# Attention layer on eight cores: scores as three fp32r products, keys kept in natural order, the head factor in the exponential's scale, and an output projection in two row tiles

## The chip, the cores and the metric

The kernel runs on all 8 cores of one Trainium2 chip. Each core computes 256 of the 2048 rows of the result, with all of the input and the weights to itself; no core talks to another. The metric is the time of the slowest core in microseconds (us).

## The reference, cut to what matters

One post-norm block: attention with 16 heads of 64 on x (2048 x 128), then a linear layer with the signs of a weight.

```python
q, k, v = split(x @ qkv_w.T)                    # 16 heads of 64
q, k = rope(q), rope(k)                         # halves of a head: t1*c - t2*s, t1*s + t2*c
scores = einsum('bhqd,bhkd->bhqk', q, k) / 8
kb = -p * log1p(a * abs(pos_k - pos_q))         # p and a: one number for each head
out = softmax(scores + kb) @ v
x = layernorm(x + out @ out_w.T)
x = layernorm(x + x @ sign(weight).T)
```

## The kernel before, in words

Work is cut into 16 units: `u = 2 * pair + qt`, a pair of heads (t = 0, 1) and one of two tiles of 128 queries. Each engine runs its own list in order, and semaphores join them. The loop `for u in range(UNITS + 3)` stands in every engine's block.

- TensorE, unit u: `score(u, 0)` (keys 0 to 1023), the projections of `work[u]`, `project_out(u - 3)`, `score(u, 1)` (keys 1024 to 2047), `times_v(u - 2)`. `unit_jobs` (L69) puts Q and four K projections of a pair in units 0, 1, 2, 4, 6, 8 and 10, and four V jobs in each odd unit; units 12 and 14 have neither. The scores of a half fill the four banks of `sc_ps`, so the next half waits until VectorE has read both heads (`biased`). A score product contracts over 64 rows; t = 0 uses rows 0 to 63 and t = 1 rows 64 to 127 (L337).
- VectorE, unit u: `bias(u, 0, t)` for both heads, `square(u - 1, 0)`, `residual(u - 3)`, `bias(u, 1, t)`, `square(u - 1, 1)`, `invert(u - 1)`; from unit 3 on `copy_bottom(u - 3)` stands ahead. `bias` (L497 to L515) is one custom operation: p times the score, which was divided by p before, plus the logarithm, with the running minimum. It writes 1024 values of `prob` with consecutive results 512 elements (2048 bytes) apart: key 4n + g goes to place 512 g + n, since the DMA below spreads four groups over partitions. `square` (L520) transposes 32 x 32 blocks of 128 x 2048.
- ScalarE, unit u: `copy_top(u - 3)`, in even units `log_distance` of the pair's second half (twice), copies of the projections out of the three banks `pj_ps` (`project_in`), in odd units `log_distance` of the next pair's first half (twice), and `exponential(u, t)` (L653) for both heads, each as soon as the minimum of its own head is there. A projection goes to a bank of `pj_ps` only when the job three before it has been read out (`bank_free`, L184).
- SyncE issues the DMAs. `rotate` copies turned rows of K for the rotary embedding, `move` (L243 to L254) carries a square's transposed blocks to `pT`, four DMAs a head. It waits until `times_v` has used the buffer (`TURNS` is 4 buffers). After the last move it loads the last layer's weight (L267), for which VectorE waits in unit 16, ahead of `copy_bottom(13)` (L560).
- GpSimd does the rotary embedding of pairs 1 to 7: three operations on 128 x 1152 for each half (L291, L292, L295).
- The attention output is copied in two parts: ScalarE takes rows 0 to 63 (`copy_top`, L663) and VectorE rows 64 to 127 (`copy_bottom`, L529) into two tiles whose other halves are zero. `project_out` multiplies each with the full 128 rows of `wo`.

```python
nc.tensor.matmul(sc_ps[:, 2 * t + cc], k[rows, qt, HALF:HEXT], k[rows, half, W * cc:W * cc + W], ...)  # L337
out = prob[c % PROBS].rearrange("p (g n) -> p n g", g=4)[:, 256 * half:256 * half + 256]               # L509
sca.activation(prob[...], prob[...], ACT.Exp, bias=neg_max[...], scale=-1.0, accum_out=row_sum[...])   # L653
```

## Time and profile before

| | |
|---|---|
| median of 3 runs | 312.99 us (311.82 to 313.99) |
| the profiled execution | 316.13 us |
| its span, slowest core (core 1) | 314.2 us |
| spans of the eight cores | 307.6 to 314.2 us |
| mean granted TensorE clock, core 1 | 0.793 |
| busy: TensorE, VectorE, ScalarE, GpSimd | 253.4, 237.5, 159.6, 111.0 us |

A row of the lines view reads: line, engine, operation, output and inputs with their shapes, count, then total busy us and mean ns of one, then the idle time before it and what ended it. A row of the timeline reads: start, duration, engine, line, operation, and in brackets the idle time ahead. The chain of waits is the work that ended last, followed back from the end; its rows read start, duration, what. One float32 matrix product leaves two records (MATMUL) and two weight loads (LDWEIGHTS).

### The profile page before, as it was taken

The page shows a single profiled execution, that of the slowest core. Times are in us where ns is not written, and L with a number is a line of the kernel's source. Part 1 is how long each engine was busy: PE and PEld are TensorE (multiplying, and loading weights), DVE is VectorE, ACT ScalarE, POOL GpSimd, SP SyncE. Part 2 cuts the span into 40 slices and gives each one's busy share as a digit, 9 for nine tenths or more (in the row PEclk, how much of TensorE's full clock was granted, in tenths as well). Part 3 has the DMA queues.
Part 4 walks back from the last instruction along what each step waited for, and adds up shares of the span by engine and source line. Part 5 has one row for each costly group of instructions (what it writes and reads, how often), then busy time and mean ns, then how long its engine had stood idle before and what let it go on. Part 6 is the DMA issues. An engine that isn't in the chain of part 4 may idle for free.

```text
span 314.2 us, 4570 instructions; the slowest of 8 cores (307.6 to 314.2 us)
## 1 busy us (share of the span) xinstructions
PE 253.4 (81%) x1744; PEld 166.7 (53%) x1744; DVE 237.5 (76%) x271; ACT 159.6 (51%) x207; POOL 111.0 (35%) x48
## 2 busy tenths in 40 slices
PE   0499585949999999999999999996999599600771
PEld 0155322713677577567746774774677277500761
DVE  3826915677799899988998998999899989940224
ACT  2164935686567465935684675658167453500021
POOL 0000009999793089119805940883000000000000
PEclk9999877966888888888888888888788668855686
DMA  4595041467976887689768869976757665688000
GB/s 108 160 270 120 0 106 47 102 183 162 208 182 141 212 222 164 144 201 227 185 146 218 206 137 212 215 171 137 184 130 170 141 136 134 136 180 228 1 2 17
DMA packets 24549, 47.47 MB, mean 151 GB/s; under 512 B 3600, under 2 KB 5520, under 8 KB 24208
## 3 DMA queue, kind: packets, MB, share of 16 engines
q1 hardware_dynamic: 24240, 45.87, 62.0%
q10 hardware_dynamic: 288, 1.31, 1.3%
q8 instruction: 14, 0.23, 0.3%
q14 instruction: 7, 0.06, 0.1%
HBM read 5.23 MB, written 0.13 MB: 17 GB/s over the span
## 4 chain that ended last, share of the span: by engine, by line
PE 74%; issue 13%; DVE 5%; DMA 3%; ACT 3%; DVEq 0%; SPq 0%; ACTq 0%
PE sc_ps L337 24%; PE o_ps L353 20%; PE pj_ps L309 11%; PE pj_ps L320 11%; PE pj_ps L365 3%; DVE prob_t L510 3%; PE sc_ps L382 2%; DMA xT_t<-xT 2%; PE pj_ps L318 2%; ACT toe_t L644 1%; DMA prob_t<-positions 1%; PE o_ps L387 1%; ACT L693 0%; DVE rope_t_t L583 0%; DVE neg_max_t L510 0%
## 5 line engine op out<-in xcount | busy, mean ns | idle before, releaser
L653 ACT ACTIVATE prob_t<-prob_t,neg_max_t 128x2048 f32<-128x2048 f32 x32 | 64.1, 2002 | 60.5 <-DVE neg_max_t L510 60.5
L337 PE MATMUL sc_ps<-raw_t 64*128 64x512 f32 x256 | 81.0, 759 | 15.9 <-DVE neg_max_t L510 9.2
L510 DVE CUSTOM_DVE_ANT_0 prob_t<-sc_ps,toe_t,neg_max_h_t 128x1024 f32<-128x1024 f32 x32 | 65.7, 2130 | 24.5 <-PE sc_ps L337 15.6
L353 PEld LDWEIGHTS o_ps<-pT_t,v_t 128*64 128x64 f32 x1024 | 67.4, 158 | 15.3 <-issue 15.1
L520 DVE STREAM_TRANSPOSE prob_t<-prob_t 128x2048 f32<-128x2048 f32 x32 | 73.8, 2309 | 0.0
L291 POOL TENSOR_TENSOR raw_t<-raw_t,rope_t_t 128x1152 f32<-128x1152 f32 x14 | 37.1, 2647 | 101.9 <-DMA rot_t<-raw_t 101.9
L353 PE MATMUL o_ps<-pT_t,v_t 128*64 128x128 f32 x1024 | 71.8, 309 | 0.8 <-issue 0.8
L510 DVE CUSTOM_DVE_ANT_0 prob_t<-sc_ps,toe_t,p_all_t 128x1024 f32<-128x1024 f32 x32 | 62.5, 2027 | 8.2 <-PE sc_ps L337 7.1
L337 PEld LDWEIGHTS sc_ps<-raw_t 64*128 64x128 f32 x256 | 28.3, 226 | 44.0 <-issue 42.0
L644 ACT ACTIVATE toe_t<-dist_t,a_all_t 128x1152 f32<-128x1152 f32 x32 | 38.1, 1244 | 0.0
L309 PEld LDWEIGHTS pj_ps<-wvT_t,xT_t 128*128 128x128 f32 x256 | 34.4, 220 | 7.0 <-issue 7.0
L295 POOL TENSOR_TENSOR raw_t<-raw_t,rot_t 128x1152 f32<-128x1152 f32 x14 | 37.0, 2642 | 1.1
L292 POOL TENSOR_TENSOR rot_t<-rot_t,rope_t_t 128x1152 f32<-128x1152 f32 x14 | 37.0, 2642 | 0.0
L309 PE MATMUL pj_ps<-wvT_t,xT_t 128*128 128x128 f32 x256 | 35.9, 308 | 0.0
L320 PE MATMUL pj_ps<-xT_t,wk_t 128*128 128x512 f32 x56 | 32.1, 727 | 3.4 <-ACT wvT_t L615 3.4
L621 ACT ACTIVATE v_t<-pj_ps 128x512 f32<-128x512 f32 x32 | 19.1, 597 | 23.6 <-PE pj_ps L309 23.6
L365 PE MATMUL pj_ps<-wo_t,o_sum_t 128*128 128x128 f32 x64 | 12.2, 322 | 21.3 <-issue 20.3
L635 ACT ACTIVATE raw_t<-pj_ps 128x512 f32<-128x512 f32 x32 | 19.0, 595 | 17.7 <-PE pj_ps L320 17.7
L365 PEld LDWEIGHTS pj_ps<-wo_t,o_sum_t 128*128 128x128 f32 x64 | 10.6, 229 | 26.4 <-issue 22.9
L320 PEld LDWEIGHTS pj_ps<-xT_t,wk_t 128*128 128x128 f32 x56 | 13.0, 234 | 18.2 <-issue 8.1
L663 ACT ACTIVATE o_sum_t<-o_ps 64x128 f32<-64x128 f32 x16 | 4.1, 255 | 30.0 <-PE o_ps L353 30.0
L320 PE MATMUL pj_ps<-xT_t,prob_t 128*128 128x512 f32 x16 | 9.2, 726 | 12.2 <-DMA xT_t<-xT 12.2
(67 smaller groups left out, 110.5 us busy)
## 6 DMA issues: line engine op xcount, KB each, us to landing
pT_t<-prob_t SPq DMA_DIRECT2D x128, 256.0 KB, 4.5
rot_t<-raw_t SPq DMA_DIRECT2D x56, 144.0 KB, 3.4
dist_t<-distances SPq DMA_DIRECT2D x1, 1088.0 KB, 8.3
xT_t<-xT ACTq DMA_DIRECT2D x1, 1024.0 KB, 6.8
pT_t<-wv SPq DMA_DIRECT2D x1, 512.0 KB, 10.3
wk_t<-wkT SPq DMA_DIRECT2D x1, 512.0 KB, 10.8
wq_t<-wqT SPq DMA_DIRECT2D x1, 512.0 KB, 11.1
wo_t<-wo SPq DMA_DIRECT2D x2, 256.0 KB, 11.9
```

The lines of the kernel that those rows point to most:

```text
L291: nc.gpsimd.tensor_tensor(r, r, cos_t[:, half], ALU.mult).then_inc(rope_step, 1)
L292: nc.gpsimd.tensor_tensor(t, t, sin_t[:, half], ALU.mult).then_inc(rope_step, 1)
L295: nc.gpsimd.tensor_tensor(r, r, t, ALU.add).then_inc(k_turned, 1)
L309: mm = nc.tensor.matmul(bank[:, P * j:P * j + P], xT[:, P * b:P * b + P], wvT[:, cols], start=True, stop=True)
L320: mm = nc.tensor.matmul(bank, w, xT[:, W * job[2]:W * job[2] + W], start=True, stop=True)
L337: mm = nc.tensor.matmul(sc_ps[:, 2 * t + cc], k[rows, qt, HALF:HEXT], k[rows, half, W * cc:W * cc + W], start=True, stop=True)
L353: mm = nc.tensor.matmul(o_ps[D * t:D * t + D, 0:P], v[:, pair % VBUFS, b, D * t:D * t + D], pT[(2 * u + t) % TURNS][:, :, b, :], start=(b ...
L365: mm = nc.tensor.matmul(bank[:, DM * t:DM * t + DM], o_sum[u % 2][:, t], wo[:, u // 2, :], start=True, stop=True)
L510: vec.tensor_tensor_reduce(out, sc_ps[:, 2 * t:2 * t + 2].rearrange("p a b -> p (a b)").rearrange(keys, g=4), toe[:, 2 * half + t][:, P * ...
L520: vec.transpose(prob[c % PROBS], prob[c % PROBS]).then_inc(squares, 1)
L644: sca.activation(toe[:, 2 * half + t], dist[:, HALF * (1 - half):HALF * (1 - half) + TOE], ACT.Ln, scale=a_all[:, h:h + 1], bias=1.0).then ...
L653: sca.activation(prob[c % PROBS], prob[c % PROBS], ACT.Exp, bias=neg_max[:, c % 4:c % 4 + 1], scale=-1.0, accum_out=row_sum[:, u % RING, t ...
```

## The change

The scores use operands of type float32r. K (and Q beside it) is rounded by ScalarE (`round_turned`) to `khi`, and GpSimd computes the rest `klo = k - khi` (for pair 0 VectorE does). A score is the sum of khi x khi, khi x klo and klo x khi in one bank. Keys stay in natural order in `prob`; in exchange `xT` is laid out as [128, 16, 32, 4], so that the K projection reads every fourth element and V reads a block in one piece. `bias` writes contiguously and has no factor p; the minimum is multiplied by p in a small operation (`scale_minimum`), and the exponential scales by -p and waits for it. ScalarE alone copies the attention output (`copy_output`), `project_out` contracts over 64 rows for each head into a bank of its own, and the zeroing of the tiles goes. `TURNS` is 3, `rot` has three buffers.

```diff
-TURNS = 4
+TURNS = 3
...
+def unit_rounds():
+    early = {u: [] for u in range(UNITS)}
+    late = {u: [] for u in range(UNITS)}
+    early[1].append((1, 0))
+    late[1].append((1, 1))
+    for pair in range(2, NPAIR):
+        for half in range(2):
+            early[2 * pair - 2 + half].append((pair, half))
+    return early, late
...
-                jobs.append(("O", u - 3))
+                jobs += [("O", u - 3, t) for t in range(2)]
...
+            nc.gpsimd.tensor_copy(xT[:], xT_first.rearrange("p (g j k) -> p j k g", g=4, k=32)).then_inc(xT_laid, 1)
...
+            def low(pair, half):
+                b = pair % KBUFS
+                pool.wait_ge(k_hi_done, rounded(pair, half))
+                nc.gpsimd.tensor_tensor(klo[b][:, half], raw[b][:, half], khi[b][:, half].bitcast(F32),
+                                        ALU.subtract).then_inc(k_lo_done, 1)
...
+                turn(pair, 0)
+                add(pair, 0)
+                turn(pair, 1)
+                low(pair, 0)
+                add(pair, 1)
+                low(pair, 1)
...
-                        mm = nc.tensor.matmul(bank, w, xT[:, W * job[2]:W * job[2] + W], start=True, stop=True)
+                        keys = (xT[:, :, :, job[2]].rearrange("p j k -> p (j k)") if pair
+                                else xT_first[:, W * job[2]:W * job[2] + W])
+                        mm = nc.tensor.matmul(bank, w, keys, start=True, stop=True)
...
-                    for t in range(2):
-                        rows = slice(D * t, D * t + D)
-                        mm = nc.tensor.matmul(sc_ps[:, 2 * t + cc], k[rows, qt, HALF:HEXT],
-                                              k[rows, half, W * cc:W * cc + W], start=True, stop=True)
+                    for n, (qp, kp) in enumerate(((khi, khi), (khi, klo), (klo, khi))):
+                        for t in range(2):
+                            rows = slice(D * t, D * t + D)
+                            mm = nc.tensor.matmul(sc_ps[:, 2 * t + cc], qp[b][rows, qt, HALF:HEXT],
+                                                  kp[b][rows, half, W * cc:W * cc + W], start=(n == 0), stop=(n == 2))
...
                 for t in range(2):
-                    mm = nc.tensor.matmul(bank[:, DM * t:DM * t + DM], o_sum[u % 2][:, t], wo[:, u // 2, :],
+                    bank_free(pe, ("O", u, t))
+                for t in range(2):
+                    rows = slice(D * t, D * t + D)
+                    mm = nc.tensor.matmul(bank_of(("O", u, t))[:, 0:DM], o_sum[u % 2][rows, :], wo[rows, u // 2, :],
                                           start=True, stop=True)
...
-                keys = "p (n g) -> p n g"
-                out = prob[c % PROBS].rearrange("p (g n) -> p n g", g=4)[:, 256 * half:256 * half + 256]
-                vec.tensor_tensor_reduce(out,
-                                         sc_ps[:, 2 * t:2 * t + 2].rearrange("p a b -> p (a b)").rearrange(keys, g=4),
-                                         toe[:, 2 * half + t][:, P * qt:P * qt + HALF][:, ::-1].rearrange(keys, g=4),
-                                         p_all[:, 2 * pair + t:2 * pair + t + 1],
+                vec.tensor_tensor_reduce(prob[c % PROBS][:, HALF * half:HALF * half + HALF],
+                                         sc_ps[:, 2 * t:2 * t + 2].rearrange("p a b -> p (a b)"),
+                                         toe[:, 2 * half + t][:, P * qt:P * qt + HALF][:, ::-1],
+                                         1.0,
...
+            def scale_minimum(u):
+                pair, first = u // 2, 2 * u % 4
+                dve.wait_ge(biased, 4 * u + 4)
+                vec.tensor_tensor(shift[:, first:first + 2], neg_max[:, first:first + 2], p_all[:, 2 * pair:2 * pair + 2],
+                                  ALU.mult).then_inc(shifted, 1)
...
-                act.wait_ge(biased, 4 * u + 2 + t + 1)
+                act.wait_ge(shifted, u + 1)
...
-                sca.activation(prob[c % PROBS], prob[c % PROBS], ACT.Exp, bias=neg_max[:, c % 4:c % 4 + 1], scale=-1.0,
+                sca.activation(prob[c % PROBS], prob[c % PROBS], ACT.Exp, bias=shift[:, c % 4:c % 4 + 1],
+                               scale=p_neg[:, 2 * (u // 2) + t:2 * (u // 2) + t + 1],
...
+            def copy_output(u):
+                act.wait_ge(pv_done, u + 1)
+                if u >= 2:
+                    act.wait_ge(out_done, u - 1)
+                sca.activation(o_sum[u % 2][:], o_ps[:, 0:P], ACT.Copy).then_inc(o_out, 1)
+
+            def round_turned(pair, half):
+                b = pair % KBUFS
+                if pair:
+                    act.wait_ge(k_turned, turned(pair, half))
+                else:
+                    act.wait_ge(first_added, half + 1)
+                sca.activation(khi[b][:, half], raw[b][:, half], ACT.Copy).then_inc(k_hi_done, 1)
...
+                    for pair, half in early_rounds[u]:
+                        round_turned(pair, half)
                     for t in range(2):
                         exponential(u, t)
+                    for pair, half in late_rounds[u]:
+                        round_turned(pair, half)
```

At the start ScalarE now does: round (0, 0), the two copies of turned V weights, the table load, two logarithms, round (0, 1), two logarithms; before, it did the table load, four logarithms and then the two copies. VectorE has `low(0)` and `low(1)` more. Pair 0 still reads x contiguously.

## Rows read from the trace of the kernel before

**Rows 1.** The page, chain that ended last: shares of the span by engine.

```profile
PE 74%; issue 13%; DVE 5%; DMA 3%; ACT 3%; DVEq 0%; SPq 0%; ACTq 0%
```

**Rows 2.** The page, busy time of each engine.

```profile
PE 253.4 (81%) x1744; PEld 166.7 (53%) x1744; DVE 237.5 (76%) x271; ACT 159.6 (51%) x207; POOL 111.0 (35%) x48
```

**Rows 3.** Chain of waits, in order of time, 156 to 186 us (units 8 and 9).

```profile
156.74 2.38 PE sc_ps L337 x8
...
159.87 4.20 PE pj_ps L320 x8
164.07 0.53 PE pj_ps L365 x4
164.60 2.32 PE sc_ps L337 x8
166.92 4.36 PE o_ps L353 x64
...
171.33 2.39 PE sc_ps L337 x8
...
185.42 2.38 PE sc_ps L337 x8
```

**Rows 4.** Groups of instructions by line.

```profile
L337 PE MATMUL sc_ps<-raw_t 64*128 64x512 f32 x256 | 81.0, 759 | 15.9 <-DVE neg_max_t L510 9.2 <-DVE neg_max_h_t L510 6.5
L520 DVE STREAM_TRANSPOSE prob_t<-prob_t 128x2048 f32<-128x2048 f32 x32 | 73.8, 2309 | 0.0
...
L510 DVE CUSTOM_DVE_ANT_0 prob_t<-sc_ps,toe_t,neg_max_h_t 128x1024 f32<-128x1024 f32 x32 | 65.7, 2130 | 24.5 <-PE sc_ps L337 15.6 <-issue 8.9
L653 ACT ACTIVATE prob_t<-prob_t,neg_max_t 128x2048 f32<-128x2048 f32 x32 | 64.1, 2002 | 60.5 <-DVE neg_max_t L510 60.5
L510 DVE CUSTOM_DVE_ANT_0 prob_t<-sc_ps,toe_t,p_all_t 128x1024 f32<-128x1024 f32 x32 | 62.5, 2027 | 8.2 <-PE sc_ps L337 7.1 <-issue 0.3
...
L487 DVE TENSOR_TENSOR raw_t<-raw_t,rope_t_t 128x1152 f32<-128x1152 f32 x2 | 2.7, 1358 | 0.3
...
L479 DVE COPY rope_t_t<-sc_ps 128x1024 f32<-128x1024 f32 x2 | 2.5, 1225 | 5.8 <-PE sc_ps L382 5.8
```

**Rows 5.** Timeline of ScalarE and a weight load, 154 to 162 us.

```profile
154.59 2.01 ACT L653 ACTIVATE prob_t<-prob_t,neg_max_t 128x2048 f32<-128x2048 f32 x1 [2.15 <-DVE neg_max_t L510]
...
158.62 0.25 ACT L663 ACTIVATE o_sum_t<-o_ps 64x128 f32<-64x128 f32 x1
...
158.78 2.39 ACT L644 ACTIVATE toe_t<-dist_t,a_all_t 128x1152 f32<-128x1152 f32 x2
...
161.07 0.46 ACT L632 ACTIVATE raw_t<-pj_ps,q_scale_t 128x256 f32<-128x256 f32 x1
...
161.58 0.44 PEld L320 LDWEIGHTS pj_ps<-xT_t,wk_t 128*128 128x128 f32 x2 [0.61 <-ACT raw_t L632]
```

**Rows 6.** Chain of waits, 214 to 229 us (unit 12).

```profile
214.12 2.39 PE sc_ps L337 x8
...
220.63 3.71 PE sc_ps L337 x8
...
228.69 2.39 PE sc_ps L337 x8
```

**Rows 7.** Timeline of GpSimd, its first operation of pair 1.

```profile
47.23 2.63 POOL L291 TENSOR_TENSOR raw_t<-raw_t,rope_t_t 128x1152 f32<-128x1152 f32 x1 [45.93 <-DMA rot_t<-raw_t]
```

**Rows 8.** Timeline of the end, 287 to 299 us.

```profile
287.88 0.54 SPq L267 DMA_DIRECT2D rope_t_t<-ffnT  x1
291.16 0.23 DVE L560 TENSOR_SCALAR rope_t_t<-rope_t_t 128x128 f32<-128x128 f32 x1 [12.56 <-DMA rope_t_t<-ffnT]
...
292.40 1.20 PE L365 MATMUL pj_ps<-wo_t,o_sum_t 128*128 128x128 f32 x4 [20.26 <-issue]
...
293.53 5.30 PE L353 MATMUL o_ps<-pT_t,v_t 128*64 128x128 f32 x64
```

**Rows 9.** Source L252, the moves: count, min/median/max of an issue in ns.

```profile
L252 SPq DMA_DIRECT2D pT_t<-prob_t x128: 542/1124/2007, 60.1 to 286.4; - x128
```

More of the change, by code:

```diff
@@ L18 @@
 F32 = mybir.dt.float32
+F32R = mybir.dt.float32r
 ALU = mybir.AluOpType
@@ L99, in layer @@
         sin_t, cos_t = rope_t[:, 0], rope_t[:, 1]
-        raw = [sb(f"raw{b}", [P, 2, HEXT]) for b in range(KBUFS)]
-        rot = [sb(f"rot{b}", [P, 2, HEXT]) for b in range(ROTS)]
         dist = sb("dist", [P, REACH])
@@ L107, in layer @@
         pT = [sb(f"pT{b}", [P, 4, NB, 32]) for b in range(TURNS)]
-        o_sum = [sb(f"o_sum{b}", [P, 2, P]) for b in range(2)]
+        o_sum = [sb(f"o_sum{b}", [P, P]) for b in range(2)]
         y = sb("y", [P, QT, DM])
@@ L195, in projected, with rounded @@
             return order[("K", pair, 2 * half + 1)] + 1 if pair else order[halves0[half][-1]] + 1
+        def rounded(pair, half):
+            return 2 * pair + half + 1
         def turned(pair, half):
@@ L246, in move @@
                 sp.wait_ge(squares, c + 1)
-                if c == 3:
+                if c == TURNS - 1:
                     sp.wait_ge(proj_out, order[("T", 1)] + 1)
@@ L286, in _ @@
             for pair in range(1, NPAIR):
-                for half in range(2):
-                    b = pair % ROTS
-                    r, t = raw[pair % KBUFS][:, half], rot[b][:, half]
-                    pool.wait_ge(rot_in[b][half], 64 * ((pair - 1) // ROTS + 1))
-                    nc.gpsimd.tensor_tensor(r, r, cos_t[:, half], ALU.mult).then_inc(rope_step, 1)
-                    nc.gpsimd.tensor_tensor(t, t, sin_t[:, half], ALU.mult).then_inc(rope_step, 1)
-                    steps[0] += 2
-                    pool.wait_ge(rope_step, steps[0])
-                    nc.gpsimd.tensor_tensor(r, r, t, ALU.add).then_inc(k_turned, 1)
+                turn(pair, 0)
[4 more added lines that the diff above has]
+                low(pair, 1)
         @block.tensor
@@ L324, in score @@
                 pair, qt = u // 2, u % 2
-                k = raw[pair % KBUFS]
+                b = pair % KBUFS
                 if pair:
-                    pe.wait_ge(k_turned, turned(pair, max(qt, half)))
+                    pe.wait_ge(k_lo_done, turned(pair, max(qt, half)))
                 else:
-                    pe.wait_ge(first_added, max(qt, half) + 1)
+                    pe.wait_ge(first_lo, max(qt, half) + 1)
                 if 2 * u + half:
@@ L489, in turn, with add, low @@
                 steps[dve_step] += 2
+            def add(half):
                 dve.wait_ge(dve_step, steps[dve_step])
-                vec.tensor_tensor(r, r, t, ALU.add).then_inc(first_added, 1)
-            for half in range(2):
-                move_cos(half)
-                turn(half)
+                vec.tensor_tensor(raw[0][:, half], raw[0][:, half], rot[0][:, half], ALU.add).then_inc(first_added, 1)
+            def low(half):
+                dve.wait_ge(k_hi_done, half + 1)
+                vec.tensor_tensor(klo[0][:, half], raw[0][:, half], khi[0][:, half].bitcast(F32),
+                                  ALU.subtract).then_inc(first_lo, 1)
+            move_cos(0)
+            turn(0)
+            add(0)
+            move_cos(1)
+            low(0)
+            turn(1)
+            add(1)
+            low(1)
             def bias(u, half, t):
@@ L575, in _ @@
                     bias(u, 1, t)
+                scale_minimum(u)
                 if u:
@@ L692, in _ @@
             move_sin(1)
+            round_turned(0, 0)
+            for job in values_turned:
+                project_in(job)
             sca.preload_act_table_set("natural_log_exp_and_others")
@@ L695, in _ @@
             act.wait_ge(params, 1)
-            for half in range(2):
-                for t in range(2):
-                    log_distance(0, half, t)
-            for job in values_turned:
-                project_in(job)
+            for t in range(2):
+                log_distance(0, 0, t)
+            round_turned(0, 1)
+            for t in range(2):
+                log_distance(0, 1, t)
             for u in range(UNITS + 3):
                 if u >= 3:
-                    copy_top(u - 3)
+                    copy_output(u - 3)
                 if u % 2 == 0 and 2 <= u < UNITS:
```

102 lines of the change are left out of this document (53 added, 49 removed).

## The prediction

> **What bounds the kernel now.** I read the busy times first, then the chain that ended last, then the chain in order of time for one pair of units, then the groups, and the timeline around each wait. TensorE is busy 253.4 of 314.2 us and VectorE 237.5 [rows 2]; 74% of the chain is TensorE [rows 1]. In units 8 and 9 the chain is TensorE without a gap: scores 2.38, four K projections 4.20, output projection 0.53, scores 2.32, times_v 4.36, and then the next scores [rows 3]. The reader is to see that the pair of units takes 28.68 us (156.74 to 185.42), 14.59 with K and 14.09 with V. VectorE is close behind: four bias operations (2.03 and 2.13 us) and two squares of 2.31 are 12.9 us of a unit [rows 4], and with the small operations it has some 14. So a gain needs both engines. In units 12 and 14, which project neither K nor Q, VectorE leads: unit 12 takes 14.57 us although TensorE has some 10 us of work, its second scores wait for bias and then run slowly (3.71 instead of 2.32) [rows 3, 6]. At the end everything waits for a small load that stands behind all moves in SyncE's queue: it is issued at 287.88, and VectorE, TensorE and the last two times_v follow it [rows 8].
>
> **Scores.** Eight K records in sequence take 4.20 us, 0.525 each; the eight score records take 2.32, because the two heads run side by side: four slots of 0.525 and 0.22 of filling [rows 3]. A record of 512 columns is thus two cycles a column at a granted clock of about 0.8 of 2.4 GHz, and a float32 product has two records, four cycles a column. A float32r product is not in the trace. Its bounds are one cycle a column (0.263 us) and the record that is nearest (0.525), and that its two heads still run side by side is taken over. I take one cycle: the change writes out as three products of rounded parts what float32 does in four, so one product of unsplit operands should be one of the four. Then a half has 2 x 3 slots of 0.263, 1.58, and 0.22: 1.80 instead of 2.32, 1.05 us less in a unit. At the other end it is 3.37, 2.1 us more in a unit.
> The Trainium skill (FP8 and Floating Point Precision, "TensorE Precision Notes") has true FP32 as four passes and reduced FP32 as a 4-byte read that is truncated; by that rule it would be one of four, and the trace agrees on the four.
>
> **Bias.** VectorE's other operations have one pace: a copy of 1024 from PSUM takes 1225 ns, a two-input operation on 1152 takes 1358 [rows 4]. Bias has 1024 columns and takes 2027, 0.78 ns a column more; what sets it apart is the write with a step of 2048 bytes. Bounds: 1.23 us (all of it is the step) and 2.03 (it is the operation itself or the backward read of `toe`, which stay). I take 1.23, a gain of 0.8 to 0.9 for each of 64, 3.4 us a unit. `copy_bottom` (0.29) goes, `scale_minimum` (0.15, as the small reads) comes. VectorE then has some 10.7 us a unit, and is no longer the bound.
> The Trainium skill (Vector Engine (DVE) Microarchitecture Reference, "Measured stream behaviour on trn2") states 1.71 ns a column where the destination hops every element and 1.05 where it does not. By that the bias would fall to about 1.2 us, an estimate from that page; the trace agrees, with 2.03 us now.
>
> **Exponentials and what is queued behind them.** Both now wait for both minima. Behind them in ScalarE's list stand the copy of the output, two logarithms and the copies of Q and K, which free the banks for the third K projection. From the end of scores (u - 1, 1): two biases and the small operation end at 2.8. From rows 5 the list then takes 4.03 (two exponentials, 154.59 to 158.62), 0.16, 2.29 and 0.46, so the bank of Q is free at 9.8. TensorE reaches the third K at 4.36 + 1.80 + 0.75 (Q, 159.12 to 159.87) + 2 x 1.05 = 9.0 [rows 3]. So it waits 0.8 us there in each unit with K, and with the passing of semaphores I count 1.0; the 0.61 it waits there now [rows 5] ran beside a product and stands in no sum. The roundings of K (some 1.25 us each, by the logarithm of the same 1152 columns, 2.39 for two [rows 5]) stand ahead of the exponentials, at a time when ScalarE waits 2.15 us for the minimum anyway.
>
> **Steady pairs.** Unit with K: 14.59 - 1.05 - 0.1 (output projection on 64 rows a head, bounds 0 to 0.26) + 1.0 = 14.4. Unit with V: 14.09 - 1.05 - 0.1 = 12.9. A pair: 27.3 instead of 28.7, 1.4 less; units 4 to 11 are four pairs: -5.6.
>
> **K's strided read.** The moving operand steps by 16 bytes. No such read is in the trace; bounds: nothing, and the 0.78 ns a column of bias's write. Paid once in each of eight records of 512 columns that is 3.2 us a pair (4.20 to 7.4), paid twice, since a column is two cycles, 6.4. Of it 1.0 hides in the new wait for the bank of Q, as TensorE comes there later. I take 1.2 us a pair, nearer to nothing because a record here wants a column only every 1.03 ns: 0.2 x 7 pairs = +1.5.
>
> **Start.** VectorE has two more operations of 1.36 [rows 4] and waits for a rounding before each; the first bias comes some 5 us later. But the copies of turned V weights now stand ahead of the logarithms, so the projections of pair 1 start sooner, and TensorE was what the second half waited for. Net to unit 1: +0.5. GpSimd has 8 operations of 2.65 for a pair instead of 6, 21.2 us against 27.3 of TensorE; it starts at 47.2 [rows 7] and is behind in units 2 and 3: the scores of unit 2 come 0.5 late, the exponentials of unit 2 some 3 late, one V copy 1.3. Against this stand the shorter scores and biases of units 1 to 3. Sum up to unit 4: -0.5. The copy of x by GpSimd runs at 12 to 20 us and is wanted at 35: nothing.
>
> **Units 12 to 15.** Unit 12: scores 1.8, two biases to 4.5, square and residual to 7.5, two biases to 10.1, the last of times_v and the next scores at 11.7: 2.9 less than 14.57 [rows 6], the same for 14, with less time at half clock counted as nothing. Units 13 and 15: -1.15 each. Sum -8.1.
>
> **End.** `copy_output` no longer stands behind the load, so times_v(14), 5.30 us [rows 8], runs ahead of it. But with `TURNS` 3 the last head's move waits for times_v(14). Its blocks land at about 282.5, times_v(14) ends at 287.8, four issues (0.54 to 1.12 each [rows 9]) follow, and the load is issued at 290 to 292.5 instead of 287.88. So -5.9 + 3.3 = -2.6.
>
> **Sum.** -5.6 + 1.5 - 0.5 - 8.1 - 2.6 = -15.3, from the profiled execution's 316.13 (span 314.2 and 1.9 around it) to 300.8. The profiled one was 3.1 above the median; from 313.0 it is 297.7.
>
> **Rivals.**
> 1. K's strided read is dear (slower). Its place is the K projections of pairs 1 to 7. Once per record: 3.2 a pair, 2.0 of it more than forecast, 7 x 1.9 = +13: 310.5. Twice per record: 6.4, 5.1 more than forecast, +36: 333. It decides above 3.4 us a pair, K at 1.8 times its time. For it: bias's 2.03 against 1.23. Against: that is another engine, and a write. [...]
> 2. A float32r product costs a whole record (0.525). Then +1.57 a half over the forecast, 32 halves, 50 us, of which 8 hide in the waits named: 339. For it: no float32 record is cheaper. Against: the four cycles above.
> 3. The change does not do what it says on VectorE: bias stays at 2.0. Then the exponentials start 1.7 us later in the frame above, the bank of Q is free at 11.5, the unit with K takes 15.9 and V 14; pairs +1.0, units 12 to 15 unchanged, end -2.6: about 314.
> 4. ScalarE and GpSimd fall further behind than counted (ScalarE has 22 of 27 us a pair): each K unit 1.5 longer, about 308.
>
> **How the numbers follow.** Forecast 0.50, own range 289 to 304. Rival 1 once 0.15, twice 0.12; rival 2 0.07; rival 3 0.10; rival 4 0.06. The range 287 to 318 leaves out rival 1 twice and rival 2, 0.19. Faster by over 1% (below 309.9; 1% is about what a measurement here tells from no change): 0.50, half of 310.5, most of rival 4: 0.62. Within: half of 310.5 and most of 314: 0.15. Slower: 0.12 + 0.07 + a part of 314: 0.23.
>
> **What would show it.** Right: score groups of 12 records in about 1.8 us; bias at 1.2 to 1.3; K records at 0.53 to 0.6 pitch; a weight load of the third K waiting for ScalarE about 1 us; times_v(14) ahead of the last load. Wrong: K records above 0.9, score halves above 2.4, bias at 2.0, ScalarE waiting for GpSimd beyond unit 3.

## The result, and the profile after

The changed kernel takes 326.86 us (median of 4 runs, 325.67 to 329.56), the kernel before beside it 313.49 (311.82 to 315.90): ratio 1.045, 95% interval 1.033 to 1.057. It is slower by some 4%, where 5% faster was forecast. The profiled execution takes 329.56 us, its span is 327.8 on core 5. In some executions, of either kernel, the cores of one die show a lower granted clock and take longer; ratios here and below leave these out.

The head of the page of the changed kernel, and the shares of its chain:

```profile
PE 247.6 (76%) x1872; PEld 170.3 (52%) x1872; DVE 219.1 (67%) x274; ACT 177.1 (54%) x223; POOL 151.5 (46%) x61
...
PE 47%; issue 20%; DVE 18%; ACT 11%; DMA 2%; SPq 1%; DVEq 0%; ACTq 0%
```

Before, the chain was TensorE for 74% [rows 1]; now it is 47%, and 20% is time in which the next engine waited for nothing that the profile shows. No engine alone is the bound any more: VectorE is 18 us less busy than before, GpSimd 40 us more [rows 2], and the span grew. That is what a chain of waits through several engines looks like.

The groups that answer to those of before [rows 4], from the page:

```profile
L399 PE MATMUL o_ps<-pT_t,v_t 128*64 128x128 f32 x1024 | 72.9, 311 | 17.6 <-issue 17.6
...
L570 DVE CUSTOM_DVE_ANT_0 prob_t<-sc_ps,toe_t,neg_max_h_t 128x1024 f32<-128x1024 f32 x32 | 39.8, 1281 | 29.8 <-PE sc_ps L384 19.0
L366 PE MATMUL pj_ps<-xT_t,wk_t 128*128 128x512 f32 x56 | 52.3, 1081 | 2.8 <-ACT raw_t L689 2.8
...
L570 DVE CUSTOM_DVE_ANT_0 prob_t<-sc_ps,toe_t 128x1024 f32<-128x1024 f32 x32 | 37.7, 1214 | 17.2 <-PE sc_ps L384 10.8
L353 PE MATMUL pj_ps<-wvT_t,xT_t 128*128 128x128 f32 x256 | 32.9, 285 | 10.3 <-ACT v_t L678 10.3
...
L583 DVE TENSOR_TENSOR shift_t<-neg_max_t,p_all_t 128x2 f32<-128x2 f32 x16 | 28.5, 1778 | 1.5
```

Bias fell from 2.03 and 2.13 to 1.21 and 1.28 us, as forecast. Three rows are not as forecast. A K record that steps through `xT` takes 1081 ns in the mean. `scale_minimum`, 256 numbers, takes 1.78 us, more than a whole bias. And the V projections, which ran without such a wait before, wait 10.3 us in all for ScalarE to empty a bank.

Units 9 and 10 in the chain in order of time (start, duration, what), which answer to [rows 3]:

```profile
160.41 1.16 PE pj_ps L353 x8
161.56 0.42 PE pj_ps L411 x4
161.99 1.40 PE sc_ps L384 x12
163.38 2.13 issue
165.51 5.38 PE o_ps L399 x64
170.90 1.60 PE sc_ps L384 x11
172.49 0.63 PE pj_ps L362 x2
173.12 7.20 PE pj_ps L366 x8
180.32 0.42 PE pj_ps L411 x4
180.74 1.41 PE sc_ps L384 x8
...
183.56 1.20 DVE prob_t L570
...
184.87 2.51 DVE shift_t L583
```

A half of the scores takes 1.40 us instead of 2.32. Eight K records take 7.20 instead of 4.20. Behind the second scores of unit 9 TensorE waits 2.13 us, and the times_v that follows takes 5.38 us instead of 4.36. The granted clock tells why that one is long; a window's columns are its start and end, its length, the busy time of each engine, the granted clock, and the DMA share and rate:

```profile
165.60:168.20 2.60, 2.60 (x36) 2.60 (x38) 2.50 (x4) 0.00 (x0) 2.59 (x1) 0.70 0.86 232
168.20:170.80 2.60, 2.60 (x32) 2.45 (x28) 2.33 (x3) 2.51 (x3) 2.60 (x2) 0.64 0.24 64
170.80:172.40 1.60, 1.60 (x14) 1.09 (x12) 0.00 (x0) 1.60 (x2) 1.60 (x2) 1.00 0.15 23
173.00:180.20 7.20, 7.20 (x9) 1.40 (x7) 4.24 (x5) 4.05 (x6) 7.12 (x4) 1.00 0.79 188
182.10:185.70 3.60, 3.60 (x66) 3.43 (x64) 3.32 (x5) 0.00 (x0) 3.60 (x2) 1.00 0.90 211
```

Behind the wait the clock is mostly at its lower level (1.2 GHz, mean 0.64 to 0.70); in the rest of the pair it is 1.00 (2.4 GHz), where the kernel before had 0.81. The same 64 records take 3.71 us at 182.06. So the wait of 2.13 us costs 3.8 here. Not every such wait does. In the same unit TensorE had stood for 1.76 us already, and the clock stayed at 1.00; and with one edit (keys in a row, below) times_v behind a wait of 2.45 us takes 3.71, at granted clock 1.00. The two rows, of the changed kernel and of that variant:

```profile
160.41 1.16 PE L353 MATMUL pj_ps<-wvT_t,xT_t 128*128 128x128 f32 x8 [1.76 <-ACT v_t L678]
```

```profile
184.87 3.71 PE L399 MATMUL o_ps<-pT_t,v_t 128*64 128x128 f32 x64 [2.45 <-issue]
```

Why the small product is slow shows in the timelines of VectorE and of GpSimd (start, duration; the last row is of unit 14, where GpSimd has no work left):

```profile
153.27 2.15 DVE L583 TENSOR_TENSOR shift_t<-neg_max_t,p_all_t 128x2 f32<-128x2 f32 x1
155.34 2.30 DVE L589 STREAM_TRANSPOSE prob_t<-prob_t 128x2048 f32<-128x2048 f32 x1
...
166.02 2.24 DVE L583 TENSOR_TENSOR shift_t<-neg_max_t,p_all_t 128x2 f32<-128x2 f32 x1
...
184.87 2.50 DVE L583 TENSOR_TENSOR shift_t<-neg_max_t,p_all_t 128x2 f32<-128x2 f32 x1
...
271.87 0.16 DVE L583 TENSOR_TENSOR shift_t<-neg_max_t,p_all_t 128x2 f32<-128x2 f32 x1
```

```profile
152.75 2.64 POOL L320 TENSOR_TENSOR raw_t<-raw_t,rot_t 128x1152 f32<-128x1152 f32 x1
165.61 2.63 POOL L325 TENSOR_TENSOR klo_t<-raw_t,khi_t 128x1152 fp32r<-128x1152 f32 x1 [10.22 <-ACT khi_t L727]
...
184.69 2.67 POOL L320 TENSOR_TENSOR raw_t<-raw_t,rot_t 128x1152 f32<-128x1152 f32 x1
```

The product ends at 155.42, 168.26 and 187.37; the GpSimd operation beside it ends at 155.39, 168.24 and 187.36. It waits each time until GpSimd's operation is over. Of the 16 products of the kernel 14 (units 0 to 13) end so, 0.01 to 0.03 us behind a GpSimd operation, and take 0.65 to 2.54 us; the two with GpSimd idle take 0.16. The bias, which reads PSUM and SBUF, does not wait. The Trainium skill (SBUF — State Buffer, "Who interferes with whom") says that a VectorE operation with two inputs in SBUF takes its second through a read interface that GpSimd uses too, and that the lock is exclusive; the trace agrees, with 2.15 to 2.50 us in the three rows above for an operation on two columns.

The spans by stage, from the start of the first scores of units 4, 12 and 15 (before 98.62, 214.12, 258.04; after 107.05, 232.85, 276.56):

| stage | forecast | measured |
|---|---|---|
| to unit 4 | +0.1 | +8.4 |
| units 4 to 11 | -4.8 | +10.3 |
| units 12 to 14 | -7.0 | -0.2 |
| unit 15 to the end | -3.8 | -4.9 |

Forecast here are the prediction's own terms, with 0.2 for K's read in each pair. The sum of the measured ones is the +13.6 of the spans. The whole miss lies ahead of unit 15. In unit 12 TensorE stands 3.12 us ahead of times_v, which then runs at half clock (granted clock 0.54 from 242.60 to 249.10):

```profile
242.55 6.63 PE L399 MATMUL o_ps<-pT_t,v_t 128*64 128x128 f32 x64 [3.12 <-issue]
```

At the end, TensorE, SyncE and VectorE stand so:

```profile
296.86 5.12 PE L399 MATMUL o_ps<-pT_t,v_t 128*64 128x128 f32 x64 [5.25 <-issue]
310.93 0.80 PE L411 MATMUL pj_ps<-wo_t,o_sum_t 64*128 64x128 f32 x4 [8.96 <-DVE y_t L607]
311.66 6.22 PE L399 MATMUL o_ps<-pT_t,v_t 128*64 128x128 f32 x64
```

```profile
306.24 0.53 SPq L293 DMA_DIRECT2D rope_t_t<-ffnT  x1
```

```profile
309.71 0.23 DVE L619 TENSOR_SCALAR rope_t_t<-rope_t_t 128x128 f32<-128x128 f32 x1 [16.30 <-DMA rope_t_t<-ffnT]
```

times_v(14) runs ahead of the load, as forecast, and ends at 301.98; only then do the last head's four moves go, and behind them the load, which VectorE awaits for 16.30 us instead of 12.56 [rows 8].

### The profile page after: what moved, and what is told of

Same layout as the page of the kernel before. It is cut to its first block, busy times and chain, and to the rows that moved or that the text cites. A ratio compares the mean times of both kernels' runs of the same rounds, so it can differ in the third digit from the quotient of the medians.

```text
span 327.8 us, 4844 instructions; the slowest of 8 cores (319.3 to 327.8 us)
## 1 busy us (share of the span) xinstructions
PE 247.6 (76%) x1872; PEld 170.3 (52%) x1872; DVE 219.1 (67%) x274; ACT 177.1 (54%) x223; POOL 151.5 (46%) x61
## 4 chain that ended last, share of the span: by engine, by line
PE 47%; issue 20%; DVE 18%; ACT 11%; DMA 2%; SPq 1%; DVEq 0%; ACTq 0%
PE o_ps L399 12%; PE pj_ps L366 11%; PE sc_ps L384 11%; ACT prob_t L710 6%; DVE shift_t L583 6%; PE pj_ps L353 5%; DVE prob_t L570 4%; PE pj_ps L411 3%; PE sc_ps L428 2%; ACT toe_t L701 1%; DVE prob_t L505 1%; DVE prob_t L507 1%; DMA prob_t<-positions 1%; SPq L278 1%; PE pj_ps L362 1%
## 5 line engine op out<-in xcount | busy, mean ns | idle before, releaser
L710 ACT ACTIVATE prob_t<-prob_t,shift_t,p_neg_t 128x2048 f32<-128x2048 f32 x32 | 66.8, 2089 | 58.8 <-DVE shift_t L583 58.8
L325 POOL TENSOR_TENSOR klo_t<-raw_t,khi_t 128x1152 fp32r<-128x1152 f32 x14 | 37.0, 2641 | 64.7 <-ACT khi_t L727 64.7
L570 DVE CUSTOM_DVE_ANT_0 prob_t<-sc_ps,toe_t,neg_max_h_t 128x1024 f32<-128x1024 f32 x32 | 39.8, 1281 | 29.8 <-PE sc_ps L384 19.0
L366 PE MATMUL pj_ps<-xT_t,wk_t 128*128 128x512 f32 x56 | 52.3, 1081 | 2.8 <-ACT raw_t L689 2.8
L570 DVE CUSTOM_DVE_ANT_0 prob_t<-sc_ps,toe_t 128x1024 f32<-128x1024 f32 x32 | 37.7, 1214 | 17.2 <-PE sc_ps L384 10.8
L353 PE MATMUL pj_ps<-wvT_t,xT_t 128*128 128x128 f32 x256 | 32.9, 285 | 10.3 <-ACT v_t L678 10.3
L384 PE MATMUL sc_ps<-khi_t 64*128 64x512 f32 x128 | 32.1, 493 | 9.8 <-POOL klo_t L325 5.1
L583 DVE TENSOR_TENSOR shift_t<-neg_max_t,p_all_t 128x2 f32<-128x2 f32 x16 | 28.5, 1778 | 1.5
L384 PE MATMUL sc_ps<-klo_t,khi_t 64*128 64x512 f32 x128 | 28.4, 435 | 0.0
L384 PE MATMUL sc_ps<-khi_t,klo_t 64*128 64x512 f32 x128 | 28.3, 433 | 0.0
L607 DVE SCALAR_TENSOR_TENSOR y_t<-pj_ps,inv_sum_t,y_t 128x128 f32<-128x128 f32 x32 | 11.0, 344 | 24.6 <-issue 17.0
L411 PE MATMUL pj_ps<-wo_t,o_sum_t 64*128 64x128 f32 x64 | 9.4, 377 | 19.2 <-ACT o_sum_t L719 10.3
```

The source lines that it names most:

```text
L353: mm = nc.tensor.matmul(bank[:, P * j:P * j + P], xT[:, b].rearrange("p k g -> p (k g)"), wvT[:, cols], start=True, stop=True)
L366: mm = nc.tensor.matmul(bank, w, keys, start=True, stop=True)
L384: mm = nc.tensor.matmul(sc_ps[:, 2 * t + cc], qp[b][rows, qt, HALF:HEXT], kp[b][rows, half, W * cc:W * cc + W], start=(n == 0), stop=(n == 2))
L570: vec.tensor_tensor_reduce(prob[c % PROBS][:, HALF * half:HALF * half + HALF], sc_ps[:, 2 * t:2 * t + 2].rearrange("p a b -> p (a b)"), to ...
L583: vec.tensor_tensor(shift[:, first:first + 2], neg_max[:, first:first + 2], p_all[:, 2 * pair:2 * pair + 2], ALU.mult).then_inc(shifted, 1)
L710: sca.activation(prob[c % PROBS], prob[c % PROBS], ACT.Exp, bias=shift[:, c % 4:c % 4 + 1], scale=p_neg[:, 2 * (u // 2) + t:2 * (u // 2) + ...
```

## The experiments

Times are medians. "Before" is the kernel before, run on the same chip. Where no ratio stands, too few comparable pairs of runs were left for one, and medians on one chip are compared. The changed kernel itself was not run again on the chips of the experiments; where a variant is set against its 326.86, the ratios to the kernel before (1.045, and the variant's) are the firmer comparison. The code is cut to what matters.

**Two suspects, alone and together** (before 312.67). The first reads p as a scalar operand, with one stream; the second reads `xT` in a row, so that keys reach K in another order (the same work, on keys that no longer fit the bias and V).

```diff
-vec.tensor_tensor(shift[:, first:first + 2], neg_max[:, first:first + 2], p_all[...], ALU.mult)
+for t in range(2):
+    vec.tensor_scalar(shift[:, first + t:first + t + 1], neg_max[:, first + t:first + t + 1], p_all[...], None, ALU.mult)
...
-keys = (xT[:, :, :, job[2]].rearrange("p j k -> p (j k)") if pair
+keys = (xT.rearrange("p j k g -> p (j k g)")[:, W * job[2]:W * job[2] + W] if pair
```

> The changed kernel with one edit: scale_minimum multiplies with two operations of one tensor input each (the factor p as a scalar operand) instead of one with two inputs from SBUF. Theory P (the small product stands still until GpSimd's running operation ends, since both want the second read of SBUF, and behind it the exponentials, the squares and the moves are late): the two take 0.15 to 0.2 us each at any time, the exponentials start 1.6 us earlier on average, the waits for the V copies (1.8) and for the moves (2.1) in odd units shrink, and the time falls by 15 to 25 us, to about 307. Rival Q (the product is slow in itself, or one-input operations wait for GpSimd too): they still take over 1 us each and the time is 327 or more. Rival R (the moves' own length is what ends the odd units): the operation is short but the time falls by under 8 us.

> The changed kernel, but the K projections of pairs 1 to 7 read 512 neighbouring columns of the rearranged x instead of every fourth; they thus project the keys of another order, nothing else changes. Theory S (the read with a step of 16 bytes costs 0.9 us a record instead of 0.43 to 0.53): eight records fall from 7.2 to 3.5 to 4.2 us, units with K are 3 us shorter, seven of them, and the time falls by some 20 us to about 307. Rival (ScalarE is late with the banks anyway, as in the forecast's own sum, so that the shorter products only wait longer for it): the records fall but the time falls by under 8 us.

> The two edits before together (K projects keys of another order here too). If the two costs add: 326.9 - 20 - 20 = about 287. If both hide the same thing, the lateness of ScalarE and of the moves: no better than the better of the two by more than 8 us, about 300.

Measured: one input 313.92 (ratio 1.005, 0.993 to 1.017), keys in a row 313.59 (1.007, 0.994 to 1.021), both 306.16 (0.984, 0.976 to 0.992). Against the changed kernel's 326.86 that is -13 for each alone and -20.7 for both; the expectations had 20 for each, and 287 or 300 for both. Each is worth 13 while the other is there, and 7 to 8 (313.92 and 313.59 to 306.16) once it is gone: part of the time is shared. The rows behind it, the product with one input, and then K in a row:

```profile
L584 DVE TENSOR_SCALAR shift_t<-neg_max_t,p_all_t 128x1 f32<-128x1 f32 x32 | 5.4, 209 | 1.6
```

```profile
L366 PE MATMUL pj_ps<-xT_t,wk_t 128*128 128x512 f32 x56 | 33.0, 722 | 13.7 <-ACT raw_t L689 13.7
```

The product fell from 1778 to 209 ns. The K records fell from 1081 to 722, and 13.7 us of waits for ScalarE to empty a bank came forward, which is the wait that the prediction had named; the slow read had covered it. With one input the V projections no longer wait for a bank either (10.3 us before the edit, 0.0 after). Both costs mended, 306.16 is still 8.5 above the forecast's 297.7.

**Squares one place earlier** (same chip): the variant with both edits, and `square(u - 1, 1)` ahead of the second bias pair, so that its moves start sooner.

> As a3_both, and VectorE transposes the second head's square together with the first one's, ahead of the second half's bias, so that its moves start some 3 us earlier against the product that wants them (K projects keys of another order here too). Theory M (in the odd units times_v waits for the four moves of the second head, 8 us from the end of the square to landing): the wait of times_v in odd units goes, 1.5 to 3 us each, and the time falls by 8 to 15 us against a3_both. Rival: the second half's bias comes 1 to 2 us later by it and holds the next scores up, and the time does not fall.

Measured: 305.08 (0.978, 0.968 to 0.989), 1 us better, which is inside the spread; the 8 to 15 us expected did not come. times_v's waits fell from 28.5 to 14.7 us, those of K for a bank rose from 3.7 to 12.4: one wait for another.

**Parts on the kernel before** (before 312.31). The first writes the bias in a row in `prob` (the keys' order then does not fit V's, so its result is not the reference's); the second issues the last load ahead of the moves of units 14 and 15.

```diff
-out = prob[c % PROBS].rearrange("p (g n) -> p n g", g=4)[:, 256 * half:256 * half + 256]
+out = prob[c % PROBS].rearrange("p (n g) -> p n g", g=4)[:, 256 * half:256 * half + 256]
...
+if u == UNITS - 1:
+    sp.wait_ge(k_turned, turned(NPAIR - 1, 1))
+    sp.wait_ge(first_added, 2)
+    sp.dma_start(fw_raw, a["ffnT"][:, :]).then_inc(fw_in, 16)
```

> The kernel before with one edit: bias writes its 1024 results next to each other instead of 2048 bytes apart, so the order of the keys in prob no longer fits that of V (which changes what is multiplied, not how much). Theory: the write alone is the dear part, bias falls from 2.0 and 2.1 us to 1.2 and 1.3; TensorE stays the bound in units with K or V, so the pairs gain little, and units 12 and 14 gain 2 to 3 us each: 305 to 309 against 313. Rival M (what ends the unit is the way from the square to times_v, over ScalarE and the moves): the same bias times and 1 to 2 us less in each unit too, about 295. Rival: bias stays at 2.0 (the step is not what costs), 313.

> The kernel before with one edit: the small load of the last layer's weight is issued ahead of the moves of units 14 and 15, not behind them. Theory: 12.6 us of VectorE's wait at the end go, and the products times_v(14) and (15) start when their moves land, from about 283 us instead of 293.5; about 7 us less, 306. Rival: the moves themselves end the kernel (the last lands at about 291), so that only 2 to 3 us are won.

Measured: 303.74 (0.976, 0.963 to 0.990) with bias at 1282 and 1343 ns; 303.40 with the early load. The gain that the change was to have from the bias is there, 8.6 us; the load alone gives 8.9.

**Keys in order, but on the way out of the bank** (before 312.31): K is projected in a row and ScalarE reads every fourth column of the bank. The result is complete. Then with one-input minima for each head, early squares and the early load.

```diff
+sca.activation(to[:, :, 0:HALF].rearrange("p h (g n) -> p h g n", g=2)[:, :, :, P * job[2]:P * job[2] + P],
+               bank.rearrange("p (n h g) -> p h g n", h=2, g=2), ACT.Copy)
```

> The changed kernel, K read without a step, and the order of the keys restored by ScalarE as it copies the projection out of its bank (it reads every fourth column of the bank and writes runs of 128). It computes the full result. Theory S (only TensorE's read is dear): K records at 0.43 us, the copies of 512 columns at 0.6 as before, and the time of a2_keys_in_a_row, 313 to 315, plus 1 to 3 us since a pair's rotation now waits for all four chunks. Rival: the stepped read of the bank costs ScalarE as much as it cost TensorE, the copies take 0.9 to 1.0 us and the gain is gone: 322 or more.

> All remedies together, with the full result: order restored on the way out, the minimum scaled by one operation of one tensor input for each head (so that each exponential waits for its own head again), both squares ahead of the second half's bias, and the last weight's load ahead of the last moves. If the costs found are the whole of the loss, it must be faster than a4_squares_early (305) by the exponential's earlier start (1.2 us in 16 units, half of it on the path, 8 us) and by the end (5 us): 290 to 296. Rival: ScalarE's list is the bound by now (it has 22 us of a pair's 27), and it comes out at 303 or above.

Measured: 319.54 (1.025, 1.013 to 1.037) and 312.47 (1.004, 0.998 to 1.011), against 313.59 with the keys in a row and otherwise the same, and 305.08 for the variant with early squares, which has neither the early load nor minima for each head. So the second missed its 290 to 296 by far. The copy itself costs nothing more. In the first of the two, the copies, and then the wait that came instead:

```profile
L693 ACT ACTIVATE raw_t<-pj_ps 128x512 f32<-128x512 f32 x28 | 16.4, 595 | 5.0 <-PE pj_ps L366 4.7
```

```profile
158.13 6.07 PE L399 MATMUL o_ps<-pT_t,v_t 128*64 128x128 f32 x64 [4.11 <-issue]
```

Each half of K now needs all four projections, so `rotate` waits longer, and in SyncE's queue the moves stand behind it. The next experiment takes that order alone.

**Moves ahead of rotations; and what the split costs** (before 314.97).

```diff
 for t in range(2):
-    for pair in turning:
-        rotate(pair, t)
     if u:
         move(u - 1, t)
+for t in range(2):
+    for pair in turning:
+        rotate(pair, t)
```

(from unit 2 on.) The variants "float32" multiply `raw` by `raw` as before the change, without rounding and without `klo`; the first of them is otherwise the changed kernel.

> d2_all with one more edit: from unit 2 on SyncE issues both moves of a unit ahead of the rotation of the new pair, which there has two units of time. Theory (in d2_all the moves of the first head stood behind the rotation, which waits for the last copy of K, and the moves were late for bias and times_v): the wait of TensorE for times_v in odd units goes from 3.5 us to under 1, and the time from 312.5 to 290 to 296. Rival (ScalarE's list or DMA throughput is the bound): 303 or above.

> The changed kernel without the split: scores as one float32 product of the turned K and Q, no rounding on ScalarE, no remainder on GpSimd; all else as changed. It computes the full result. If the split is worth what it saves TensorE (1.4 to 1.6 us a half against 2.1 to 2.4, 1.3 us a unit), undoing it costs 15 to 20 us: 342 or more. If its companions (14 roundings of 1.15 us on ScalarE, 14 operations of 2.64 on GpSimd, which hold the small product up more often, and a faster clock for fewer products at the same time) eat that gain, it is the same or faster: 320 to 327.

> g1_rotations_last without the split: float32 scores, no rounding, no remainder. If the split pays once the waits are gone: 8 to 15 us slower than g1_rotations_last. If it does not: the same or faster, about 290.

Measured: 295.99 (0.941, 0.934 to 0.947) for the order alone, 16.5 below the same kernel with rotations first, which ran on another chip (ratio 1.004). The changed kernel without the split is 315.15 (1.006, 1.001 to 1.011), 11.7 below the changed one; the good order without the split is 290.72, with a wide spread (288.82 to 306.19); the same kernel on another chip, the three-buffer variant of the next section, has a ratio of 0.922 (0.914 to 0.930), below 0.941. So the three fp32r products pay in neither: at granted clock 1.00 a half takes 1.40 us against 1.99 in float32, some 19 us over 32 halves, but in the first case they bring the changed kernel's small product from 1.06 to 1.78 us (GpSimd has 14 more operations of 2.65 for it to wait on) and 5.11 us of waiting for `klo` ahead of the first scores of unit 2. Start to unit 4 and units 12 to 14 are each some 5 to 6 us shorter without it, units 4 to 11 only 2.

**Three or four buffers for the moved blocks.** First on the kernel before with the early load, then on the best variant.

```diff
-TURNS = 4
+TURNS = 3
```

On the best variant the fourth buffer comes with two buffers for the turned rows in place of three, as in the kernel before, so that pair differs in both.

> b3_load_early (the kernel before with the last weight loaded early) with three buffers of transposed probabilities instead of four. Theory: in the loop nothing changes, since a move finds its buffer free anyway; at the end the last head's moves wait for times_v(14), 3 to 4 us, so 306 to 308 against 303.4 of b3_load_early. Rival: the moves of the second head in each unit wait for times_v too, the loop gets longer, and it is 312 or more.

> The fastest variant so far (float32 scores, keys put in order by ScalarE, one-input minimum for each head, squares and load early, moves ahead of rotations) with a fourth buffer for the moved blocks and two buffers for the turned rows, as before. Theory (in the tail the last head's move waits for times_v(14) with three buffers, 5.3 to 6.6 us, and times_v(15) stands 6.0 to 7.4 us behind it; the two variants of the kernel before that differ in this alone were 303.4 and 311.8): times_v(15) follows times_v(14) within 3 us, the end comes 4 to 8 us earlier, 283 to 287 in place of 290.7. In the loop nothing changes. Rival (the fourth buffer matters in the loop too, where moves wait for times_v of two units before): unit starts in units 4 to 12 come closer than 6.9 us a half, and it is below 282. Rival 2 (the 8 us between those two were clock and chip, not the buffer): 289 to 292.

Measured: 311.84 (before 314.97) and 285.93 (before 308.89; 0.925, 0.916 to 0.935). Each stood on another chip than its sibling (303.40 and 290.72), and the second was not lower against its own "before" (0.925 against 290.72/314.97 = 0.923), so all four ran once more on one chip (before 316.12).

> The kernel before with the last load issued ahead of the moves of units 14 and 15, four buffers, now on one chip with its three-buffer sibling. Theory (the third buffer's absence puts the last move behind times_v(14)): 303 to 304 where the kernel before is 312 to 315, and 5 to 8 us below the sibling. Rival (chip and clock made the difference): within 2 us of the sibling.

> The same with three buffers, nothing else. Theory: 5 to 8 us above the sibling with four, times_v(15) starting 6 to 8 us after times_v(14) ended, where the sibling has 2 to 3. Rival: within 2 us of it.

> The variant of the changed kernel with float32 scores, ordered copies, one-input minimum, early squares and load, moves ahead of rotations, three buffers. Theory: 4 to 7 us above the variant with four buffers on this chip. Rival (the two came out alike against the kernel before, 0.923 and 0.925 of it, so the buffer is worth nothing and the chips differ): within 2 us of it.

> The same with four buffers for the blocks and two for the turned rows. Theory: 284 to 287, 0.91 of the kernel before; times_v(15) 3.3 us after times_v(14) ended. Rival: within 2 us of the variant with three.

Measured: 306.58 with four and 312.43 with three (0.980, 0.962 to 0.998), 5.9 us between medians whose runs overlap (299.95 to 308.70, and 307.02 to 314.57); and 290.78 with three (0.922, 0.914 to 0.930) and 282.43 with four (0.893, 0.885 to 0.900), 8.4 us, with no overlap (288.17 to 291.86, and 281.27 to 286.28). That chip and clock alone made the difference is ruled out by the second pair. times_v(14) and times_v(15) on the kernel before, with four buffers and then with three:

```profile
279.27 6.61 PE L354 MATMUL o_ps<-pT_t,v_t 128*64 128x128 f32 x64 [1.00 <-issue]
...
288.22 5.74 PE L354 MATMUL o_ps<-pT_t,v_t 128*64 128x128 f32 x64 [1.11 <-issue]
```

```profile
285.03 5.15 PE L354 MATMUL o_ps<-pT_t,v_t 128*64 128x128 f32 x64 [0.88 <-issue]
...
297.34 5.80 PE L354 MATMUL o_ps<-pT_t,v_t 128*64 128x128 f32 x64 [6.05 <-issue]
```

With four the second starts 2.3 us after the first ends, with three 7.2: the last move must wait for times_v(14) to end, and then issue and land. In the other pair it is 3.3 and 7.4. From start to start of the two products that is 3.4 us more with three buffers (8.95 against 12.31) and 3.6 in the other pair (9.17 against 12.81); in the first runs, on different chips, it is 4.9 (8.84 against 13.74) and 4.6 (9.66 against 14.23). What is beyond that in the 5.9 and 8.4 us is not explained by the end: in the two traces shown unit 4 starts at 95.74 with four buffers and at 101.85 with three, so 6.1 of the 9.1 us by which the last times_v starts later stand there already, and no run tells why. 282.43 is the fastest version of the study.

**The second input once more**, in the best variant with four buffers, at the same place for each head, so that nothing but the kind of operation differs (before 308.89).

> The same variant with four buffers, but the minimum is multiplied by p with the two-input operation on one column for each head, in place of the one-input operation; nothing else. Theory (a VectorE operation with two inputs in SBUF waits for the end of the GpSimd operation beside it, and the exponentials, squares and moves hang on it): the product takes 0.7 to 1.3 us in the mean of 32, where the one-input one takes about 0.2, a time near 0.1 to 0.2 where GpSimd is idle and up to 2.6 where it runs; the whole is 4 to 12 us above the variant with one input. Rival (the price came from the changed kernel's lack of slack and is hidden here): the product is as dear, but the time within 2 us. Rival 2 (the price was the wait for two heads and not the second input): the product takes 0.2.

Measured: 294.51 (0.954, 0.945 to 0.962) against 285.93 on the same chip, 8.6 us for 32 products of one column each. The group, VectorE, and GpSimd beside it:

```profile
L586 DVE TENSOR_TENSOR shift_t<-neg_max_t,p_all_t 128x1 f32<-128x1 f32 x32 | 26.0, 813 | 2.1
```

```profile
110.20 0.16 DVE L586 TENSOR_TENSOR shift_t<-neg_max_t,p_all_t 128x1 f32<-128x1 f32 x1
...
121.48 1.04 DVE L586 TENSOR_TENSOR shift_t<-neg_max_t,p_all_t 128x1 f32<-128x1 f32 x1
...
123.76 1.36 DVE L586 TENSOR_TENSOR shift_t<-neg_max_t,p_all_t 128x1 f32<-128x1 f32 x1
```

```profile
103.14 2.65 POOL L328 TENSOR_TENSOR raw_t<-raw_t,rot_t 128x1152 f32<-128x1152 f32 x1
119.86 2.64 POOL L321 TENSOR_TENSOR raw_t<-raw_t,rope_t_t 128x1152 f32<-128x1152 f32 x1 [14.08 <-DMA rot_t<-raw_t]
122.46 2.63 POOL L322 TENSOR_TENSOR rot_t<-rot_t,rope_t_t 128x1152 f32<-128x1152 f32 x1
```

At 110.20 GpSimd is idle and the product takes 0.16 us. At 121.48 it ends at 122.52, GpSimd's at 122.50; at 123.76 at 125.12, GpSimd's at 125.09. The rival that the wait for both heads was the price falls.

## Why the prediction was wrong, point by point

- **The small product** ("`scale_minimum` (0.15, as the small reads)"): the step that failed most. 1.78 us in the mean, and every exponential hangs on it. Its reading with two inputs in SBUF is worth 13 us in the changed kernel, 7 beside faster K, and 8.6 in the best variant. [rows 7] had GpSimd's operations on view, and the prediction priced its load but not what it does to VectorE; no bound above 0.15 was taken.
- **K's strided read**: the mechanism was rival 1, "once per record", and the size was 7.36 us for eight records against 3.60 in a row at the same clock, so 3.8 us a pair where 1.2 was taken, and 3.2 by rival 1 (paid twice would be 6.4). The two rows, of the changed kernel and of the variant with both edits:

```profile
172.96 7.36 PE L366 MATMUL pj_ps<-xT_t,wk_t 128*128 128x512 f32 x8
```

```profile
159.24 3.60 PE L366 MATMUL pj_ps<-xT_t,wk_t 128*128 128x512 f32 x8
```

  The argument that "a record here wants a column only every 1.03 ns" did not cover it: it got one every 1.8 ns (7.36/8/512). What it cost in time was 13 us, or 8 with the product mended; rival 1 had +13 over the forecast. The chance of 0.15 was given to the rival that came, but its price alone ends at 310.5.
- **Which wait is next**: the prediction named the bank of Q, about 1.0 us. That wait showed in full only where K was fast (13.7 us in all, against 2.8 in the changed kernel). The prediction took no wait in a unit with V, and two came. The V projections wait for ScalarE, whose exponentials are late by the product: 1.76 us in unit 9, 10.3 in all. And the prediction did not name the way from `square(u - 1, 1)` over four issues and a landing to times_v. In VectorE's list that square stands right behind the product: the product of unit 8 ends at 155.42, the square starts there, SyncE issues its moves from 157.66 on, and times_v starts at 165.51. This is 2.13 us of idle time in unit 9, and 1.7 more since times_v runs at the lower clock there.

```profile
157.66 17.36 SPq L278 DMA_DIRECT2D pT_t<-prob_t  x12
```

  In [rows 3] times_v follows the scores without a gap, and how little slack lay there was not asked.
- **The split's companions**: the term of the start had the place (unit 2 waits for GpSimd), its size was wrong. `score(2, 0)` waited 5.11 us for `klo` where 0.5 was forecast; to unit 4 the kernel lost 8.4 us, where the terms came to +0.1. Without the split the changed kernel is 11.7 us faster.
- **Units 12 to 14**: forecast -7.0, measured -0.2. The bias did get shorter, but TensorE waits for what hangs on the exponentials: in unit 12 it waits 2.59 us for the copy of the output and 3.12 ahead of times_v (no releaser is named there; the moves are what times_v awaits), and times_v then takes 6.63, where the prediction counted on less time at half clock. With both edits, the one-input product and keys in a row, these three units take 38.5 us (215.46 to 253.92) instead of 43.7.
- **The end**: forecast -3.8 with unit 15, measured -4.9. Here the steps held in the main. From the start of times_v(13) to the end of times_v(15) the kernel before takes 36.72 us (267.71 to 304.43) and the changed one 33.83 (284.05 to 317.88), -2.9 where -2.6 was forecast; what is left of the -4.9, -2.0, is unit 15, where -1.2 was forecast. The price of three buffers, 3.3, is near the 3.4 to 4.9 of the four pairs of traces; the medians of the pairs on one chip differ by more (5.9 and 8.4 us), and that rest is open.
- **Right**: a half of the scores has six slots of one cycle a column (forecast 1.80 at granted clock 0.81, measured 1.40 at 1.00); bias at 1.21 and 1.28; VectorE no longer the bound; times_v(14) ahead of the load; rivals 2 and 3 did not happen. The prediction called the 2.03 us of the bias in agreement with the Trainium skill (Vector Engine (DVE) Microarchitecture Reference, "Measured stream behaviour on trn2"); its 1.71 ns for each of 1024 columns comes to 1.75 us, an estimate from that page, so that agreement is rough, while the 1.21 to 1.28 us without the step are what was estimated.

The range reached to 318 for K's read alone; it had no room for a second cost of the same size, and beyond the bank of Q the forecast took every other engine to have slack.

## What to carry to other kernels

Price a tiny operation by what its engine must wait for, not by its size: a VectorE operation with two inputs in SBUF beside a busy GpSimd took up to 2.54 us here, and the form with a scalar operand 0.21. When a bound engine is relieved, follow the longest way through the others (here minimum, exponential, square, four moves, times_v) and count its slack; behind some of these waits, not all, TensorE also came back at half its clock here. A queue's order and the number of its buffers were worth more (16.5 us for the moves ahead of the rotations, 8.9 for the early load, 5.9 to 8.4 for the fourth buffer) than the three fp32r products, which cost time in both kernels where they were taken out.

## What the runs showed of the hardware that was not expected

- A two-input VectorE operation on 128x1 or 128x2 numbers ends with the GpSimd operation beside it: 0.16 us when GpSimd is idle, up to 2.54 when it runs. With p as a scalar operand it takes 0.21 on 128x1 in either case.
- TensorE reading its moving operand with a step of 16 bytes takes 0.92 us for a float32 record of 512 columns, and 0.45 in a row (7.36 and 3.60 for eight), both at granted clock 1.00. ScalarE reading PSUM with the same step takes 595 ns, as in a row (591 to 596).
- A float32r product has one record of some one cycle a column; two heads on 64 rows each run side by side, 0.233 us for the two (1.40 for six such pairs of 512 columns at granted clock 1.00).
- The granted clock was 0.81 where TensorE ran without a gap, 1.00 between gaps, and 0.64 to 0.70 right behind a gap of 2.13 us (yet 1.00 behind one of 2.45 in the variant with keys in a row), so that fewer products also brought a higher clock, and some of the waits took a part of it back.
